# Attention in chunks: first scores of the next chunk moved into the last unit, and transfers, copies and fills reordered

## The edit

The first scores of chunk c + 1 move from its unit 0 to the front of unit 7 of chunk c. ScalarE reads an output tile before it copies the turned probabilities. The counts of fills change, and unit 7 gets three more in front of the scores. Each unit's items are now split by hand into those before and those after the weighing; the values (A v) move from unit 2 to unit 4, the turned x1 (F x1T) behind the weighing of unit 7, and F mT ahead of A xT. SyncE spreads one copy of the queries, stores the keys, then spreads the other copy, then the keys. VectorE's residual is written at the head of unit 6 instead of the end of unit 5.

```diff
@@ -66,18 +66,19 @@
 
 
 SLOTS = [
-    ["A xT", "F mT", "A xS"],
-    ["A q", "A k0"],
-    ["A k1", "A v"],
-    ["F sel", "A vm"],
-    [],
-    ["F aT", "F y"],
-    [],
-    ["F x1T"],
+    (["F mT", "A xT"], ["A xS"]),
+    (["A q", "A k0"], []),
+    (["A k1"], []),
+    (["F sel", "A vm"], []),
+    (["A v"], []),
+    (["F aT"], ["F y"]),
+    ([], []),
+    ([], ["F x1T"]),
 ]
 
 
-FILL = (1, 1, 2, 2, 3, 1, 3, 2)
+FILL = (0, 0, 1, 2, 1, 0, 4, 2)
+FILL_FIRST = (0, 0, 0, 0, 0, 0, 0, 3)
 
 
 class Plan:
@@ -100,11 +101,11 @@
             n = 2 * len(a) + len(af) * (c - 1) + af.index(name)
         return n % 2, n // 2 + 1
 
-    def now(self, u, prepare, finish):
-        return [n for n in self.slots[u] if (prepare if n[0] == "A" else finish)]
-
-
-ATTENTION = Plan(SLOTS)
+    def now(self, u, prepare, finish, part=None):
+        return [n for n in (self.slots[u] if part is None else part) if (prepare if n[0] == "A" else finish)]
+
+
+ATTENTION = Plan([early + late for early, late in SLOTS])
 spare_bank = ATTENTION.at
 
 
@@ -199,7 +200,7 @@
         filled = [sem(f"spare{i}_filled") for i in range(2)]
         emptied = [sem(f"spare{i}_emptied") for i in range(2)]
         hi_made = sem("high_parts_made")
-        parts_stored = sem("query_and_key_parts_stored")
+        q_stored, k_stored = sem("query_parts_stored"), sem("key_parts_stored")
         q_spread, k_spread = sem("query_rows_spread"), sem("key_rows_spread")
         vm_stored, vm_spread = sem("value_means_stored"), sem("value_means_spread")
         scored = sem("scores_filled")
@@ -256,34 +257,35 @@
                 wait(sp, q_spread, 128 * m)
                 wait(sp, k_spread, 128 * m)
 
-                def store_part(rows, parts, number):
-                    sp.dma_start(rows[par, :, number].rearrange("j r n -> r j n"), parts[:].rearrange("p b l -> p (b l)")).then_inc(parts_stored, 16)
-
-                def spread_parts(tile, rows, first, done):
-                    for copy in range(2):
-                        for j in range(4):
-                            row = 32 * j + 2 * HD * copy
-                            block = rows[par, j, first[copy]:first[copy] + 2]
-                            sp.dma_start(tile[row:row + 2 * HD, par].rearrange("p t b l -> p (t b l)"),
-                                         block.rearrange("a (d t) n -> (a d) (t n)", t=4)).then_inc(done, 16)
+                def store_part(rows, parts, number, done):
+                    sp.dma_start(rows[par, :, number].rearrange("j r n -> r j n"), parts[:].rearrange("p b l -> p (b l)")).then_inc(done, 16)
+
+                def spread_parts(tile, rows, first, copy, done):
+                    for j in range(4):
+                        row = 32 * j + 2 * HD * copy
+                        block = rows[par, j, first:first + 2]
+                        sp.dma_start(tile[row:row + 2 * HD, par].rearrange("p t b l -> p (t b l)"),
+                                     block.rearrange("a (d t) n -> (a d) (t n)", t=4)).then_inc(done, 16)
 
                 sp.wait_ge(hi_made, 3 * m + 1)
-                store_part(k.q_parts, qhi, 0)
-                store_part(k.q_parts, qhi, 2)
+                store_part(k.q_parts, qhi, 0, q_stored)
+                store_part(k.q_parts, qhi, 2, q_stored)
                 b, n = spare_bank(c, "A q")
                 sp.wait_ge(emptied[b], n)
-                store_part(k.q_parts, qlo, 1)
+                store_part(k.q_parts, qlo, 1, q_stored)
                 wait(sp, scored, UNITS * c)
-                sp.wait_ge(parts_stored, 80 * m + 48)
-                spread_parts(QS, k.q_parts, (0, 1), q_spread)
+                sp.wait_ge(q_stored, 48 * m + 48)
+                spread_parts(QS, k.q_parts, 0, 0, q_spread)
                 sp.wait_ge(hi_made, 3 * m + 3)
-                store_part(k.k_parts, khi, 0)
+                store_part(k.k_parts, khi, 0, k_stored)
                 for name in ("A k0", "A k1"):
                     b, n = spare_bank(c, name)
                     sp.wait_ge(emptied[b], n)
-                store_part(k.k_parts, klo, 1)
-                sp.wait_ge(parts_stored, 80 * m + 80)
-                spread_parts(KS, k.k_parts, (0, 0), k_spread)
+                store_part(k.k_parts, klo, 1, k_stored)
+                spread_parts(QS, k.q_parts, 1, 1, q_spread)
+                sp.wait_ge(k_stored, 32 * m + 32)
+                spread_parts(KS, k.k_parts, 0, 0, k_spread)
+                spread_parts(KS, k.k_parts, 0, 1, k_spread)
                 b, n = spare_bank(c, "A vm")
                 sp.wait_ge(emptied[b], n)
                 sp.dma_start(k.vm_rows[par], vmean[:]).then_inc(vm_stored, 16)
@@ -427,29 +429,34 @@
                             last = pe.transpose(bank[:, P * t:P * t + P], x1s[:, t], ident[:])
                     last.then_inc(filled[b], 1)
 
-                def score(u):
+                def score(cc, u, side):
 
                     t, jp = u // 2, u % 2
                     if u == 0:
-                        pe.wait_ge(q_spread, 128 * (c + 1))
-                        pe.wait_ge(k_spread, 128 * (c + 1))
-                    wait(pe, scores_read, UNITS * c + u - 1)
+                        pe.wait_ge(q_spread, 128 * (cc + 1))
+                        pe.wait_ge(k_spread, 128 * (cc + 1))
+                    wait(pe, scores_read, UNITS * cc + u - 1)
                     for tt in range(4):
                         for jj in range(2):
                             for b2 in range(2):
                                 j, b = 2 * jp + jj, 2 * t + b2
                                 last = pe.matmul(psS[u % 2][L * b2:L * b2 + L, jj, SW * tt:SW * (tt + 1)],
-                                                 QS[32 * j:32 * j + 32, par, tt, b, :],
-                                                 KS[32 * j:32 * j + 32, par, tt, b, :], start=True, stop=True)
+                                                 QS[32 * j:32 * j + 32, side, tt, b, :],
+                                                 KS[32 * j:32 * j + 32, side, tt, b, :], start=True, stop=True)
                     last.then_inc(scored, 1)
 
-                def turn(u):
-
-                    g = UNITS * c + u - 1
-                    wait(pe, turned_kept, g)
-                    for _ in range(FILL[u % UNITS] + (2 if c == NCH - 1 else 0)):
+                def fill(u, count):
+
+                    wait(pe, turned_kept, UNITS * c + u - 1)
+                    for _ in range(count):
                         pe.matmul(psP[:].rearrange("p q l -> p (q l)"), QS[:, par, 0, 0:2, :].rearrange("p b l -> p (b l)"),
                                   QS[:, par, 1].rearrange("p b l -> p (b l)"), start=True, stop=True)
+
+                def turn(u):
+
+                    g = UNITS * c + u - 1
+                    fill(u, FILL[u % UNITS] + (2 if c == NCH - 1 else 0))
+                    wait(pe, turned_kept, g)
                     pe.wait_ge(probs, g + 1)
                     for q in range(4):
                         last = pe.transpose(psP[:, q], PR[:, (u - 1) % 2, 2 * q:2 * q + 2, :].rearrange("p a l -> p (a l)"),
@@ -473,20 +480,21 @@
                     last.then_inc(weighed, 1)
 
                 for u in range(UNITS):
-                    if scores:
-                        if u == 0:
-                            score(0)
-                        if u + 1 < UNITS:
-                            score(u + 1)
+                    if scores and FILL_FIRST[u]:
+                        fill(u, FILL_FIRST[u])
+                    if scores and u + 1 < UNITS:
+                        score(c, u + 1, par)
+                    if prepare and u + 1 == UNITS:
+                        score(c + 1, 0, nxt)
                     if (scores and u >= 1) or (u == 0 and finish):
                         turn(u)
-                    names = ATTENTION.now(u, prepare, finish)
-                    for name in names[:2]:
+                    early, late = (ATTENTION.now(u, prepare, finish, part) for part in SLOTS[u])
+                    for name in early:
                         item(name)
 
                     if (scores and u >= 2) or (u < 2 and finish):
                         weigh(u)
-                    for name in names[2:]:
+                    for name in late:
                         item(name)
 
             run_bodies(pe, body)
@@ -511,7 +519,8 @@
                         act.copy(xT[:, :, L:KW], bank[:, 0:BC * SELW].rearrange("p (b s) -> p b s", s=SELW)
                                  ).then_inc(emptied[b], 1)
                     elif name == "A q":
-                        wait(act, parts_stored, 80 * (c + 1))
+                        wait(act, q_stored, 48 * (c + 1))
+                        wait(act, k_stored, 32 * (c + 1))
                         act.activation(qhi[:], bank[:].rearrange("p (b l) -> p b l", l=L), ACT.Identity,
                                        bias=bqs[:, 0:1]).then_inc(hi_made, 1)
                     elif name in ("A k0", "A k1"):
```

(24 more changed lines are left out.)

## What the kernel has to compute

```python
Q, K, V = proj(Wq, bq), proj(Wk, bk), proj(Wv, bv)
QK_s = jnp.einsum('bhld,bhsd->bhls', Q, K[:, :, sample_idx, :]) * scale
M = QK_s.max(axis=-1) - QK_s.mean(axis=-1)
_, top_idx = jax.lax.top_k(M, U)
scores = jnp.einsum('bhud,bhld->bhul', Q_red, K) * scale
out_red = jnp.einsum('bhul,bhld->bhud', jax.nn.softmax(scores, axis=-1), V)
out = V.mean(axis=2) broadcast; out[top_idx] = out_red
x = _layernorm(x + (out @ Wo + bo))
```

## Where the time went without the edit

| what | before |
|---|---|
| median of 3 runs (lowest to highest) | 1355.34 us (1353.19 to 1356.04) |
| profiled execution: time, span | 1353.6 us, 1351.8 us |
| attention's steady stretch, 67 to 474 us | 407 us |
| busy there: PE, VectorE, ScalarE | 342.88, 297.80, 223.89 us |
| granted clock of TensorE there | 0.86 |
| fills (line 451) in 65 to 480 us | 65.1 us in 197 |
| KS transfers, issue to landing | 128 of 100 KB, 4.1 us (2.5 to 5.8) |
| QS transfers, issue to landing | 128 of 64 KB, 2.6 us |

### Profiler output for the unedited kernel

How to read it: one execution, slowest core, us unless ns; L and a number is a source line. 1 busy time by engine, 2 the same in 40 slices (tenths; PEclk the granted TensorE clock), 3 DMA queues, 4 the chain that set the end, 5 groups by cost and what they waited for, 6 DMA issues and landing times. The chain is left out here.

```text
span 1351.8 us, 26761 instructions
## 1 busy us (share of the span) xinstructions
PE 1178.8 (87%) x9362; PEld 883.2 (65%) x9362; DVE 1015.4 (75%) x2624; ACT 711.7 (53%) x1378; POOL 461.5 (34%) x421
## 2 busy tenths in 40 slices
PE   2688888888888888399999999999977999999996
PEld 1466666656665565277777777777756877777774
DVE  1477767777667776378888888888855888898896
ACT  1355555555555554245555555464544566666664
POOL 1012111111111121166566656666641233323332
PEclk9788878888788888599999999999997999999999
DMA  2444444443344340233343333333305444455441
GB/s 78 100 104 105 105 100 100 105 115 102 94 103 107 97 106 15 71 117 108 109 127 95 100 115 128 95 92 122 112 17 141 134 133 132 139 133 135 134 139 32
DMA packets 116406, 141.84 MB, mean 105 GB/s; under 512 B 33073, under 2 KB 69809, under 8 KB 116273
## 3 DMA queue, kind: packets, MB, share of 16 engines
q1 hardware_dynamic: 116272, 140.14, 38.3%
HBM read 113.80 MB, written 26.28 MB: 104 GB/s over the span
## 5 line engine op out<-in xcount | busy, mean ns | idle before, releaser
L887 POOL TENSOR_TENSOR hl<-hg,hh 128x512 fp32r<-128x512 f32 x176 | 235.6, 1349 | 172.8 <-ACT hh L985 172.1
L985 ACT CAST hh<-hg 128x512 fp32r<-128x512 f32 x256 | 158.2, 618 | 182.6 <-DVE hg L1052 182.5
L1052 DVE SCALAR_TENSOR_TENSOR hg<-psH,gs 128x512 f32<-128x512 f32 x256 | 175.5, 686 | 57.2 <-PE psH L949 50.8
L554 ACT COPY PT<-psP 128x512 f32<-128x512 f32 x128 | 74.5, 582 | 156.2 <-PE psP L455 156.2
L616 DVE TENSOR_REDUCE nmax<-psS 128x8 f32<-128x512 f32 x128 | 87.3, 682 | 66.3 <-PE psS L441 66.3
L1335 ACT ACTIVATE sg<-psgate 128x512 f32<-128x512 f32 x144 | 85.7, 595 | 87.5 <-PE psup L1296 83.6
L469 PE MATMUL psO<-VB,PT 128*64 128x18 f32 x2048 | 98.1, 227 | 31.9 <-ACT O L547 31.9
L469 PEld LDWEIGHTS psO<-VB,PT 128*64 128x64 f32 x2048 | 87.0, 158 | 59.3 <-ACT PT L554 42.9
L1381 DVE TENSOR_TENSOR tu<-sg,cwb 128x512 f32<-128x512 f32 x128 | 93.9, 734 | 42.1 <-issue 24.0
L1275 POOL TENSOR_TENSOR hl<-hg,hh 128x512 fp32r<-128x512 f32 x48 | 66.6, 1388 | 164.3 <-ACT hh L1342 162.3
L332 POOL TENSOR_TENSOR rstd<-vare,minus_half 128x4 f32<-128x4 f32 x16 | 16.3, 1018 | 311.7 <-DVE vare L701 311.7
(11 more groups left out here) (183 smaller groups left out, 2748.4 us busy)
## 6 DMA issues: line engine op xcount, KB each, us to landing
gs<-gate_rows SPq DMA_DIRECT2D x128, 256.0 KB, 4.0
cwb<-cw_rows SPq DMA_DIRECT2D x256, 128.0 KB, 3.2
KS<-k_parts SPq DMA_DIRECT2D x128, 100.0 KB, 4.1
QS<-q_parts SPq DMA_DIRECT2D x128, 64.0 KB, 2.6
xr<-x_rows SPq DMA_DIRECT2D x32, 256.0 KB, 2.7
xin<-in_x SPq DMA_DIRECT2D x32, 128.0 KB, 2.8
q_parts<-qhi SPq DMA_DIRECT2D x32, 128.0 KB, 2.2
att<-vm_rows SPq DMA_DIRECT2D x32, 128.0 KB, 3.0
```

The lines of the kernel that those rows point to most:

```text
L887: pool.tensor_tensor(hl[:, u % 4], hg[:, u % 4], hh[:, u % 4].bitcast(F32), ALU.subtract).then_inc(lo_made["gpsimd"], 1)
L985: act.copy(hh[:, u % 4], hg[:, u % 4]).then_inc(hi_made, 1)
L1052: stt(hg[:, u % 4], psH[g % HELD][:], 0.0, gs[:, u // 2], ALU.max, ALU.mult).then_inc(gated, 1)
```

## Forecast, written ahead of the run

In the attention stage no engine is full; the chain TensorE, VectorE, ScalarE and back was taken to bound it. 3.3 + 0.9 - 1.5 = 2.7 us a chunk, 40 us over 15 boundaries, gave 1315 us, range 1288 to 1346.

## Measured

The edit cost 0.8% of the run time.

The change made the kernel slower: 1365.55 us median (1362.88 to 1366.87, 4 runs) against 1354.26 us of the kernel before (4 runs), ratio 1.008 with the interval 1.0059 to 1.0101. A time is the median of all runs of a kernel while a ratio leaves its slow runs out, so the two need not match where runs spread.

A forecast was written before the change was run, and what follows sets the result against it.

The forecast's parts named there:

- the first scores: At the chunk boundary: VectorE's wait for a chunk's first scores, 3.3 us a chunk, should nearly vanish if keys are there.
- the output tile: Attention stage: reading it first takes the copy out of TensorE's waits, 1.9 us a chunk; 0.9 us counted as gain.
- a longer query wait: Attention stage: the wait for the query's high part, 1.8 us a chunk, should grow; 1.5 us a chunk counted against.
- The strongest slow case: Chunk boundary: keys land 1.5 us late every chunk, TensorE stands before first scores; 1377 us; chance of slower 0.12.
- The fills: Attention stage: fills drop from 15 to 14 a chunk, counted as no term.

## Review

### Why the prediction was wrong

The forecast was 1315 us (1288 to 1346), a gain of 40 us; the kernel took 1365.55 us against 1354.26 us, ratio 1.008. The gain was added up from three terms a chunk: 3.3 us for the first scores, 0.9 us for the output tile, less 1.5 us for a longer query wait.

- **The main cause has no term in the forecast.** It left out that the values (A v) are made in unit 4 instead of unit 2. That move made the kernel slower. There A v follows F sel on the same PSUM bank, and VectorE empties that bank only behind its own unit 4. TensorE waits 2.0 us a chunk in front of the values; ScalarE, which must copy them ahead of unit 4's exponential, waits 3.4 us; and VectorE's wait for the output projection (y) grows from 1.4 to 6.7 us a chunk. With the values put on the other bank, by swapping two items of unit 3, the kernel took 1319.39 us (ratio 0.976): 43 us for the bank, with the low clock that came with it. With the values back in unit 2 it took 1320.25 us in the median (ratio 0.967 by its two fastest runs, 0.976 by the median). The same move alone, in the kernel before, gave 1423.38 us (1.049).
- **Going round the banks was not enough.** The page "Perfetto Trace Analysis" of the Trainium skill, section Optimizing Tensor Performance, says that independent matmul groups should go round the PSUM banks, so that emptying one bank overlaps with the matmuls of the next. The trace agrees, with a condition: the banks did go round here, and TensorE still waited 2.0 us, because the engine that empties the bank was late.
- **The largest gain was mis-sized.** The wait for the first scores, 3.3 us a chunk, did go. But it was counted as time. With the values on the other bank, putting the first scores back into their own chunk left the time where it was, 1319.32 against 1319.39 us: there the term is worth nothing. The wait for the first scores was 1.5 us a chunk again and that for y 0.9 us longer, while the waits for the query (1.7 to 0.9 us) and for the turned measures (1.2 us to next to nothing) became shorter. Idle time of VectorE at one place is not a gain if the next thing that it needs comes no sooner. In the changed kernel itself, with its collision, the lead was not taken away.
- **The query wait did not grow.** It was to be 1.5 us a chunk longer; it went from 1.8 to 1.5 us, and was 1.7 us with the values on the other bank.
- **The strongest slow case was the wrong one.** It had the keys landing 1.5 us late in every chunk. In the changed kernel no wait for keys stands among those of the steady stretch: in one chunk their last issue ended at 220.08 us, they land in 4.4 us by the median, and the scores that need them ran at 229.91 us. With the values on the other bank there was such a wait, at 4 of 14 boundaries and 5.2 us in all, so the case was not empty, only small.
- **The output tile read first did what was said of the wait**: 24.6 us of TensorE's waits in the steady stretch became 0.3 us in the whole run. What it is worth in time was not run alone.
- **The fills were called no term, and miscounted.** The forecast has them drop from 15 to 14 a chunk; the tables of the diff give 15 and 13 (10, and 3 in front of the first scores). With the old counts in the changed kernel the runs were 1364.74 to 1392.51 us, against 1362.88 to 1366.87 us, and the clock of the stretch was 0.85 against 0.80. So the new counts are not the loss; whether they helped is not shown.
- **The clock is the smaller part of the loss, by estimate.** In one chunk the granted clock was 0.94 ahead of the wait for the bank and 0.50 for 12 us behind it, and the y matmuls took 2.08 us. With fills in front of the values the clock stayed at 1.00 there in 8 of 12 chunks, and the time was 1354.01 us, ratio 0.9985: about 13 of the 43 us, for a low stretch came back at the chunk boundary. At equal clock the other bank shortens the wait for y by 2.2 to 2.4 us a chunk (6.73 to 4.35 us at 0.50, 3.98 to 1.75 us at 1.00), 31 to 34 us over 14 chunks. The page "TensorE: Matmul & The Clock Gate" of the Trainium skill, Part 1, calls the throttled state the default that activity releases; the run with fills agrees so far as fills in the idle time held the clock at that place. It does not follow that a busy engine is a fast one: in the low stretches TensorE was busy for 10.82 of 12.00 us (0.50) and for 11.79 of 12.00 us (0.57).

The forecast's number was nearly that of the kernel without the collision (1319.39 us), but that is luck: the lead that it counted on gave nothing there. Which of the other parts makes those 33 us (output tile, item order, fills, keys) was not taken apart.

The kernel before had given the means to see the collision. Twelve items go round two banks, so the neighbours of A v follow from the table, and VectorE's copy of the choice behind unit 4 stands in its list.

### What to carry to other kernels

When an item moves in a list that goes round a few buffers, write down for its new place which buffer it gets, which engine empties that one, and when in that engine's list; then what stands behind the item on each in-order engine that must serve it. A swap of two neighbours can change the buffer, and here it gave back 43 us, about what the move had cost. And before a wait is counted as gain, find what the waiting engine needs next and whether that comes sooner too.

### What the runs showed of the hardware

Fills in the idle time took the low clock away at one place, and some of it came back at another. In the kernel before, one chunk ran at 1.00 in units 4 to 6 and at 0.63 at the boundary. In the changed kernel the 8.5 us ahead of y were at 0.50 in 11 of 12 chunks. With fills in front of the values they were at 1.00 in 8 of 12, and the boundary ahead of one such chunk was at 0.57; the mean of the stretch from 67 to 474 us rose from 0.80 to 0.88. The same matmuls took 1.97 us at the low clock and 1.15 us at the full one (values), 2.08 and 1.13 us (y).

That mean says little about the time: 0.85 with the old fills in the changed kernel (1364.74 us in that execution), 0.85 without the lead of the first scores (1319.38 us); 0.88 with fills in front of the values (1363.36 us), 0.89 with the values on the other bank (1319.88 us).
